# First attention layers of a two-layer transformer tower: scores made a second time with keys on partitions, in place of turning the probabilities

**Profiler page.** The page is one execution under the profiler, slowest core; times in us unless marked ns, Lnnn a source line. Parts: engine busy times, 40 slices in busy tenths (PEclk is TensorE's granted clock), DMA queues, the critical chain, the costliest instruction groups (busy, mean ns, idle before and its releaser), DMA issues. The chain is left out here.

```text
span 1009.2 us, 16071 instructions
## 1 busy us (share of the span) xinstructions
PE 843.3 (84%) x5560; PEld 574.4 (57%) x5561; DVE 606.4 (60%) x1743; ACT 359.5 (36%) x992; POOL 186.2 (18%) x227
## 2 busy tenths in 40 slices
PE   5687988988989889889879889888685769999992
PEld 4445756746756656657557567456262446666661
DVE  1458678667686766885775886755635324444444
ACT  1224414415325224333234244152221425555550
POOL 2001312211212103013013122122120710000044
PEclk9679999988999989999989999988786979999995
DMA  9600000010000010000000000000353611111134
GB/s 381 225 15 1 2 6 1 1 36 1 1 6 1 2 35 2 6 1 1 23 14 2 5 1 1 6 1 2 136 244 111 238 50 42 52 42 42 52 100 120
DMA packets 25224, 50.69 MB, mean 50 GB/s; under 512 B 4678, under 2 KB 21164, under 8 KB 23612
## 3 DMA queue, kind: packets, MB, share of 16 engines
q1 hardware_dynamic: 19724, 39.36, 11.1%
q0 software_dynamic: 3840, 4.49, 1.7%
q10 hardware_dynamic: 1584, 5.83, 1.6%
HBM read 37.61 MB, written 12.03 MB: 49 GB/s over the span
## 5 line engine op out<-in xcount | busy, mean ns | idle before, releaser
L1358 PE MATMUL ps<-arena,xsT 128*128 (+1 forms) x264 | 127.1, 606 | 0.2 <-DVE xsT L1519 0.2
L406 PE MATMUL ps<-arena,xT 128*119 128x256 f32 (+4 forms) x360 | 96.4, 395 | 23.8 <-ACT xT L709 15.0
L709 ACT ACTIVATE xT<-ps 128x238 f32<-128x238 f32 x70 | 25.7, 368 | 233.6 <-PE ps L397 233.6
L880 POOL TENSOR_TENSOR rstd<-ve,roots 119x1 f32<-119x1 f32 (+1 forms) x60 | 34.5, 575 | 298.4 <-DVE ve L954 298.4
L406 PEld LDWEIGHTS ps<-arena,xT 128*119 128x119 f32 (+1 forms) x360 | 60.6, 207 | 50.1 <-ACT xT L709 21.0
L521 PE MATMUL ps<-arena,xT 128*119 128x512 f32 (+1 forms) x160 | 84.0, 663 | 0.0
L1358 PEld LDWEIGHTS ps<-arena,xsT 128*128 128x128 f32 x264 | 48.9, 196 | 36.3 <-issue 34.7
L1373 PE MATMUL ps<-arena,hmT 128*128 (+1 forms) x264 | 64.3, 387 | 0.7 <-ACT hmT L1440 0.7
L1373 PEld LDWEIGHTS ps<-arena,hmT 128*128 128x128 f32 x264 | 51.3, 195 | 22.1 <-issue 15.6
L1035 DVE TENSOR_REDUCE mxh<-ps 119x4 f32<-119x476 f32 (+1 forms) x80 | 48.4, 605 | 24.9 <-PE ps L476 18.3
L744 ACT ACTIVATE arena<-ps,mxh 119x119 f32<-119x119 f32 x160 | 43.2, 406 | 28.9 <-DVE mxh L1037 28.6
(11 more groups left out here) (299 smaller groups left out, 1771.5 us busy)
## 6 DMA issues: line engine op xcount, KB each, us to landing
arena<-in_experts SPq DMA_DIRECT2D x6, 1536.0 KB, 15.2
arena<-in_experts ACTq DMA_DIRECT2D x3, 1536.0 KB, 15.2
arena<-in_l SPq DMA_DIRECT2D x1, 3882.0 KB, 27.2
arena<-in_patches SPq DMA_DIRECT2D x10, 357.0 KB, 3.2
expert_rows<-zeros SPq DMA_DIRECT2D x24, 128.0 KB, 5.1
xs<-expert_rows SPq DMA_DIRECT2D x24, 128.0 KB, 2.1
expert_out<-y SPq DMA_DIRECT2D x24, 128.0 KB, 1.7
arena<-in_l SPq DMA_DIRECT2D x1, 2757.0 KB, 12.5
```

What stands on the lines that cost most here:

```text
L406: last = mm(PS[u][:tk, bank, lo:lo + n], xT[u][:, c * TOK:c * TOK + tk], w[:, c * n:(c + 1) * n], start=(c == 0), stop=(c == KC - 1))
L709: return A(xT[u][:, to * TOK:(to + 2) * TOK], PS[u][:, bank, 0:2 * TOK], ACT.Copy)
L880: G.tensor_tensor(rstd[u][:tk, :], ve[u][:tk, :], roots[:tk, 0:1], ALU.pow).then_inc(rstd_ready[half], 1)
L1358: last = mm(PS[u][:, 1 + p, :], xsT[u][:, c * 128:(c + 1) * 128], view(arena[:], e_at + (p * KC + c) * FF, [1, FF]), start=(c == 0), stop= ...
```

**Old kernel.**

| what | value |
|---|---|
| time, median of three | 1011.41 us |
| profiled execution | 1011.05 us, span 1009.2 us, granted TensorE clock 0.911 |
| TensorE matmul / weight load busy | 843.3 / 574.4 us |
| VectorE / ScalarE / GpSimd busy | 606.4 / 359.5 / 186.2 us |
| maxima, one bank (L1035, VectorE) | x80, mean 605 ns |
| exponential, one head (L744, ScalarE) | x160 and x160, mean 406 and 374 ns |
| last 264 us (second phase), TensorE busy | 214.3 us |

**Computes.**

```python
x -> patches (64 images, 17 tokens each, 256 wide, float32)
x = x_norm + L0_attn(x_norm)          # 16 heads of 16, softmax over the 17 tokens of an image
# L0_attn
logits = einsum('bhqd,bhkd->bhqk', q, k) * scale
attn   = softmax(logits, axis=-1)
values = einsum('bhqk,bhkd->bhqd', attn, v);  out = values @ W_out.T + b_out
# L0_ffn: the same kind of attention with rotated q and k and a causal mask, then 2 of 8 experts
scores = where(causal, einsum('bqhd,bkhd->bhqk', q, k) * scale, -inf)
attn   = softmax(scores, axis=-1);  ctx = einsum('bhqk,bkhd->bqhd', attn, v)
x1 = layer_norm(x + ctx @ out_w.T + out_b, ln1);  out = layer_norm(x1 + moe(x1), ln2)
# second layer: gated linear attention with 4 routed memories, then an 8-expert feed-forward
```

**Patch.** Both attentions of the first layer. The scores with queries on partitions are now used for the maxima alone (one VectorE instruction over all four banks). TensorE turns the maxima, ScalarE copies them, and TensorE makes the scores again with keys on partitions: turned mask, one product per head, and one product per head that subtracts the head's maximum (`minus_head` against the turned maxima). ScalarE takes the exponential of a whole bank. The result is already turned and goes into the value products as it is; the sums of the softmax come from products with `ones_by_half`, and ScalarE makes their reciprocals as exp(-ln). The places that set the order of all steps on every engine are new; the number of steps of `back` and `begin` is unchanged.

```diff
...
-           ("headmask", 2),
+           ("headmask", 2), ("ones_by_half", 64), ("minus_head", 4 * TOK),
...
-        "begin": (53, 74.4, 83.5, 105, 105),
 ...
+        "begin": (157.5, 416.9, 441.2, 533.4, 646.3),
+        "front": (-208.7, -118.9, -83.4, -71.5, -51.9, -26.5, -25.1, -4.2, -1.2, 1.9, 1.9, 34.4, 34.4, 50.4, 50.4,
+                  115.2, 136.6, 153.2, 236.9, 274.8, 279.7, 280.6, 280.6, 306.5, 319.9, 413.5),
...
-        mxh = two("mxh", [128, H0])
-        rden = two("rden", [128, H0])
+        mxh = two("score_max", [128, 128])
+        mT = two("score_maxT", [128, TOK])
...
                            view(masks[:], k * TOK, [0, 4], [1, tk]), start=True, stop=False)
+                    strips = [slice(32 * b, 32 * b + 32) for b in range(4)]
                     for c in range(KC):
                         for b in range(4):
-                            strip = slice(32 * b, 32 * b + 32)
                             last = mm(view(PS[u][:tk, b, :], 2 * c * TOK, [TOK, 2], [1, tk]),
-                                      qT[u][strip, c * TOK:c * TOK + tk],
-                                      view(kPT[u][strip], 2 * c * TOK, [TOK, 2], [1, tk]), start=False, stop=(c == KC - 1))
-                            if c == KC - 1:
-                                last.then_inc(scores, 1)
-                    for hf in (0, 1):
+                                      qT[u][strips[b], c * TOK:c * TOK + tk],
+                                      view(kPT[u][strips[b]], 2 * c * TOK, [TOK, 2], [1, tk]), start=False, stop=(c == KC - 1))
+                    last.then_inc(scores, 1)
+                    mask_turned = view(masks[:], 2 * k * TOK, [0, 4], [1, tk])
+                    yield
+                    pe.wait_ge(maxed, nth(i, k, 2, u))
+                    tp(PS[u][:, 3, 0:tk], mxh[u][:tk, :], C["turner"][:tk, :tk]).then_inc(max_turned, 1)
+                    for b in range(3):
+                        mm(view(PS[u][:tk, b, :], 0, [TOK, 4], [1, tk]), identb[:, :tk], mask_turned, start=True, stop=False)
+                    yield
+                    pe.wait_ge(max_copied, nth(i, k, 2, u))
+                    mm(view(PS[u][:tk, 3, :], 0, [TOK, 4], [1, tk]), identb[:, :tk], mask_turned, start=True, stop=False)
+                    for j in range(4):
+                        for b in range(4):
+                            mm(PS[u][:tk, b, j * TOK:j * TOK + tk], kPT[u][strips[b], j * TOK:j * TOK + tk],
+                               qT[u][strips[b], j // 2 * TOK:j // 2 * TOK + tk], start=False, stop=False)
+                    for j in range(4):
+                        for b in range(4):
+                            last = mm(PS[u][:tk, b, j * TOK:j * TOK + tk], C["minus_head"][strips[b], j * TOK:j * TOK + tk],
+                                      mT[u][strips[b], :tk], start=False, stop=(j == 3))
+                    last.then_inc(shifted, 1)
+                    for c in range(KC):
                         yield
-                        for hd in range(8 * hf, 8 * hf + 8):
-                            if hd % 4 == 0:
-                                pe.wait_ge(exped, nth(i, 4 * k + hd // 4, 8, u))
-                            last = tp(PS[u][:tk, hd // 4, (hd % 4) * TOK:(hd % 4) * TOK + tk],
-                                      dA[u][:tk, hd * TOK:hd * TOK + tk], C["turner"][:tk, :tk])
-                        last.then_inc(p_turned, 1)
-                    yield
-                    pe.wait_ge(pt_act, nth(i, k, 2, u))
-                    pe.wait_ge(rden_ready, nth(i, k, 2, u))
-                    for c in range(KC):
-                        last = tp(PS[u][:, 1, c * TOK:c * TOK + tk], rdx[u][:tk, c * 128:(c + 1) * 128], C["turner"][:tk, :tk])
-                    last.then_inc(rden_turned, 1)
-                    yield
-                    pe.wait_ge(pt_dve, nth(i, k, 2, u))
-                    for c in range(KC):
+                        pe.wait_ge(exped, nth(i, 4 * k + 2 * c + 1, 8, u))
+                        for half in (0, 1):
+                            for q in range(4):
+                                hd = 8 * c + 2 * q + half
+                                last = mm(PS[u][32 * q:32 * q + 32, 1, c * TOK:c * TOK + tk], C["ones_by_half"][:tk, half * 32:(half + 1) * 32],
+                                          dA[u][:tk, hd * TOK:hd * TOK + tk], start=(half == 0), stop=(half == 1))
+                        if c == KC - 1:
+                            last.then_inc(rden, 1)
                         for half in (0, 1):
                             for q in range(4):
                                 hd = 8 * c + 2 * q + half
                                 last = mm(PS[u][32 * q:32 * q + 32, 0, c * TOK:c * TOK + tk], vS[u][:tk, hd * 32:(hd + 1) * 32],
-                                          kPT[u][:tk, hd * TOK:hd * TOK + tk], start=(half == 0), stop=(half == 1))
+                                          dA[u][:tk, hd * TOK:hd * TOK + tk], start=(half == 0), stop=(half == 1))
                     last.then_inc(av, 1)
                     yield
...
             def front(u, i):
                 tk = tokens(u, i)
+                own = Steps(act, own_f["act"])
                 for k in (0, 1):
                     if k == 1:
                         yield
@@ -736,21 +747,20 @@
                         yield
                         copy_turn(u, "f", nth(i, 1, TF, u), bank=0, to=2).then_inc(turn_copied["f"], 1)
                         yield from copy_q(u, tk, i, 1)
+                    yield
+                    act.wait_ge(max_turned, nth(i, k, 2, u))
+                    A(mT[u][:, :tk], PS[u][:, 3, 0:tk], ACT.Copy).then_inc(max_copied, 1)
                     for b in range(4):
-
                         yield
-                        act.wait_ge(maxed, nth(i, 4 * k + b, 8, u))
-                        for hd in range(4 * b, 4 * b + 4):
-                            last = A(dA[u][:tk, hd * TOK:hd * TOK + tk], PS[u][:tk, hd // 4, (hd % 4) * TOK:(hd % 4) * TOK + tk],
-                                     ACT.Exp, scale=float(D0) ** -0.5, bias=mxh[u][:tk, hd:hd + 1])
-                        last.then_inc(exped, 1)
-                    yield
-                    act.wait_ge(p_turned, nth(i, 2 * k, 4, u))
-                    turned_heads = [512, 2], [TOK, 4], [1, tk]
-                    A(view(kPT[u][:tk], 0, [4 * TOK, 2], [TOK, 4], [1, tk]), view(PS[u][:tk, 0, :], 0, *turned_heads), ACT.Copy).then_inc(pt_act, 1)
-                    yield
-                    act.wait_ge(rden_turned, nth(i, k, 2, u))
-                    A(rdT[u][:], PS[u][:, 1, 0:2 * TOK], ACT.Copy).then_inc(rden_copied, 1)
+                        act.wait_ge(shifted, nth(i, k, 2, u))
+                        A(view(dA[u][:tk], 4 * b * TOK, [TOK, 4], [1, tk]), view(PS[u][:tk, b, :], 0, [TOK, 4], [1, tk]),
+                          ACT.Exp, scale=float(D0) ** -0.5).then_inc(exped, 1)
+                    yield
+                    act.wait_ge(rden, nth(i, k, 2, u))
+                    rd = view(rdT[u][:], 0, [TOK, KC], [1, tk])
+                    own.mark(A(rd, view(PS[u][:, 1, :], 0, [TOK, KC], [1, tk]), ACT.Ln))
+                    own.wait()
+                    A(rd, rd, ACT.Exp, scale=-1.0).then_inc(rden_copied, 1)
                 yield
                 copy_turn(u, "f", nth(i, 2, TF, u)).then_inc(turn_copied["f"], 1)
                 yield
@@ -758,6 +768,7 @@
                 yield
                 act.wait_ge(c_turned, nth(i, 0, 1, u))
                 A(cT[u][:NE0, :], PS[u][:NE0, 0, 128:128 + TOK], ACT.Copy).then_inc(c_copied, 1)
+                own.end()
...
                     if k == 1:
                         yield from copy_v(u, tk, i, 1)
                         yield from split_keys(u, tk, i, 1)
-                    for b in range(4):
-
-                        yield
-                        dve.wait_ge(scores, nth(i, 4 * k + b, 8, u))
-                        m = mxh[u][:tk, 4 * b:4 * b + 4]
-                        mark(V.tensor_reduce(m, view(PS[u][:tk, b, :], 0, [TOK, 4], [1, tk]), AX.X, ALU.max))
-                        wait()
-                        TS(m, m, -float(D0) ** -0.5, None, ALU.mult).then_inc(maxed, 1)
-                    for b in range(4):
-                        yield
-                        dve.wait_ge(exped, nth(i, 4 * k + b, 8, u))
-                        mark(V.tensor_reduce(rden[u][:tk, 4 * b:4 * b + 4], view(dA[u][:tk], 4 * b * TOK, [TOK, 4], [1, tk]), AX.X, ALU.add))
-                    wait()
-                    mark(V.reciprocal(rden[u][:tk, :], rden[u][:tk, :]))
-                    wait()
-                    V.tensor_copy(view(rdx[u][:tk], 0, [D0, H0], [1, D0]), view(rden[u][:tk], 0, [1, H0], [0, D0])).then_inc(rden_ready, 1)
-                    yield
-                    dve.wait_ge(p_turned, nth(i, 2 * k + 1, 4, u))
-                    V.tensor_copy(view(kPT[u][:tk], 8 * TOK, [4 * TOK, 2], [TOK, 4], [1, tk]),
```

(55 more changed lines are left out.)

**Effect.** The edit cost 3.4% of the run time.

The changed kernel takes 1046.35 us (median of four, 1045.13 to 1047.73); the kernel before takes 1010.38 us beside it. The ratio is 1.0343, 95% interval 1.0322 to 1.0364.

What follows compares the result with a forecast made beforehand. The prediction took TensorE as the busiest engine in the first phase, where the change acts: 1011 + 13 us of added TensorE work - 28 us of idle time won = 996, say 997 us, range 970 to 1028.

Steps and rivals of the forecast that it cites:

- TensorE is the busiest engine, so its own work counts nearly in full: First phase, 50 to 690 us: TensorE works 556.6 of 640 us, so its added or removed work counts nearly in full.
- TensorE's added 3.2 us less 2.5 us gone: Each attention pass: masks, scores, shifts, sums and one turn added, probability and reciprocal turns gone; plus 0.7 us, 13 in all.
- a third of TensorE's 83 us of idle time goes: First phase: lighter VectorE and ScalarE let the other half's norms, masks and expert sums come earlier; minus 28 us.
- The wait that the forecast named: First phase: TensorE's loads stood 32.8 us waiting for normalized rows, the kind of wait expected to shrink.
- The strongest way to the other side: Attention: wide maximum, turn, copy and shift form an uncovered chain, no idle time won, 13 us paid; 1026 us; slower 0.28.
- The orders, which the forecast left unpriced: New order of steps on the engines: noted as new, with no profile row to price them, so no size given.
- The second phase stays as it is: The phase after the first, where the change does not act: no change in time claimed.

**Why the prediction was wrong.**

**The outcome.** The change was forecast to bring the kernel from 1011 to 997 us; it took it to 1046 us. The main cause: TensorE bounds the first phase, and the change gives it more work, 3.4 us for each group of 119 tokens where the forecast had 1.4. Over nine full groups that is about 31 us, against 36 us by which the kernel became slower. Net, the profile puts all of the 36 us on TensorE: busy 35.3 us more in the first phase, idle 0.7 us more. Two runs bear the work out: 3.0 us a group of extra products put into the old kernel made it 2.7% slower, and taking 1.9 us a group of real ones (those that subtract the maxima) out of the changed kernel brought it from 3.4% to 1.4% above the old time, though over four groups only 7.5 of the 10.3 us that came back were the products, as the clock and the idle time moved as well. Of the 49 us between forecast and measurement, the idle time that was not won is 28 and the work that was priced too low about 18. The 3 us that are left fit the lower clock, as told below.

**TensorE is the busiest engine, so its own work counts nearly in full: right.** Of TensorE time added to the old kernel, 82% came out as time (10.1 of 12.2 us in four groups).

**TensorE's added 3.2 us less 2.5 us gone, plus 0.7 us for each of the 18 full attention passes, 13 us in all: the step that failed on the side of the work, about 31 us.** From start to start the timeline has 3.8 us added and 2.1 us gone, plus 1.7 us a pass. The forecast divided a group's busy time by its count and took the quotient for one product, but a float32 product leaves two records: 16 column sums (the products that make the softmax's sums) are 32 records. So the column sums were put at 0.6 us and took 0.87; the narrow scores and the shifts were put at 1.3 together and took 1.9. The turns leave one record each, so no such factor made up for it on the side of what goes; they were put at 139 ns, from a group's busy time over its count, and stood 104 ns apart. The four masks, put at 1.2 us, took 0.9.

**VectorE and ScalarE save, and a third of TensorE's 83 us of idle time goes, minus 28 us: the step that failed by most.** VectorE did become lighter by 64 us and ScalarE by 46 us in the first phase. In four steady groups TensorE's idle time fell only from 37.1 to 33.2 us, 1.0 us a group, and over the whole phase not at all (125.2 us before, 125.9 us after). The wait that the forecast named, TensorE's loads for normalized rows, did not shrink: 32.8 us before (100 to 680 us), and after, from 100 to 715 us:

```profile
PEld ps L397 <- DVE xn L970: 33.3, 16, 3.4
```

Where TensorE's idle time stands in the four groups, changed kernel:

```profile
PE ps L397 <- DVE xn L970: 13.1, 8, 2.9
...
PE ps L397 <- DVE arena L1068: 2.8, 2, 1.4
PE ps L397 <- DVE area L1068: 2.8, 2, 1.4
...
PE ps L483 <- DVE score_max L1044: 1.7, 4, 0.4
PE ps L541 <- ACT cT L770: 1.4, 4, 0.3
```

And kernel before:

```profile
PE ps L397 <- DVE xn L958: 9.9, 4, 3.3
...
PE ps L406 <- DVE xT L1053: 3.3, 4, 0.8
PE ps L397 <- DVE xa L966: 2.7, 4, 0.7
```

The waits for norms (L958 and L966 before, L970 after) are 12.6 and 13.1 us, although VectorE is 27 us less busy in these groups. Waits of 11.6 us did go, among them the one for the scaled values (L1053). But 8.7 us of new ones came: for a rotation (L1068, 5.6 us), for the maximum (L1044, 1.7 us) and for a copy of the expert weights (L770, 1.4 us).

**The strongest way to the other side, a serial chain that nothing covers, 1026 us: right that the chain costs, wrong in how.** Scores, one VectorE maximum of 2.14 us, its turn, its copy and the shift do cost time: with the chain taken out and every TensorE instruction kept, the kernel stood 1.1% above the old one in place of 3.4%. But TensorE stood idle just as long with it as without it, 33 us in four groups. What changed is how fast it works: the granted clock of that stretch was 0.93 with the chain and 0.96 without, and the same 2590 records took 267.2 and 257.1 us. With only the maximum cut from 2.14 to 0.65 us it was again 257.1 us, and the kernel stood 1.2% above the old one. TensorE's clock stood at half for 41.0 of the 300.4 us of the changed kernel, and for 20.5 of 290.2 us in either of these two runs. In the kernel before it was 30.7 of 286.7 us. So leaving out the chain gives back more clock time than the change had cost, and the 27 us that it returned and the 31 us of added work do not exclude each other. In the changed kernel the clock stood at half, 1.2 GHz, over the six patch products that begin each of the four groups, and they took 4.54 us; without the chain it stood at 2.4 GHz over them in three of the four groups and they took 2.86 us. Ahead of them, TensorE waited 0.42 us for the maximum and then 1.11 us for a norm in the changed kernel; without the chain the 0.42 us were gone and the 1.11 us stood, in the group in which the clock fell as in the others. Which of its idle moments lets the clock fall was not isolated. The Trainium skill (TensorE: Matmul & The Clock Gate, What's actually happening) says that TensorE's default state is throttled and that activity releases it, at either 1.2 or 2.4 GHz; the patch products agree on the two levels, with a granted clock of 0.50 over them in one kernel and 1.00 in the other.

So the account of a steady group is: 71.7 us before; plus 3.4 us of TensorE work; plus about 1.0 us because the clock was lower; minus 1.0 us of idle time; 75.1 us after. The 1.0 us of the clock is what is left of the busy time, which rose by 4.4 us a group (267.16 - 249.62 over four groups); counted directly, 10.3 us more at half clock cost about 5.1 us in four groups, 1.3 us a group. Without the chain the same account has plus 3.4 us of work, minus 1.3 us by the clock and minus 1.0 us of idle time, 72.8 us, and 72.6 us were measured. The experiments that each gave back 2% or more overlap: all of them also raised the clock. Taking out work and chain together was not tried.

**The orders, which the forecast left unpriced.** Going back to the old ones does not help: the new operations in the old order took 1097.7 us, 8.6% above the old kernel, and the old operations in the new order took 1157.2 us, 14.5% above it. Neither run separates what the new order has of the 36 us, so that share stays open. It is not free. VectorE's instructions lie differently against GpSimd's now, and some became more than four times as long, which is told below; one of them stands in the chain that ends in the 1.4 us waits for L1068 above, 5.6 us in four groups, where the kernel before has at most 0.4 us.

**The second phase stays as it is: right.** The last 242 us, from the last product of the first phase on, are within 1 us of before: 1045.9 - 804 against 1009.2 - 768.

**What to carry to other kernels.**

On the engine that bounds a stage, price every added instruction by the distance between starts in the timeline, and first divide a group's count by the number of operations in the code: a float32 product left two records here, and the net work was taken at less than half of its size. Work taken from an engine that is not the bound is worth only the waits that it ends last, and those must be named one by one; a share of the idle time is no estimate, and here the one wait that had been named did not move (32.8 and 33.3 us). A chain that TensorE hardly waits for can still cost 2% through the granted clock, so compare busy time for the same number of records and not idle time alone, and count the time at half clock in the kernel before as well.

**What was not expected of the hardware.**

**The clock can cost more than the waits do.** Over four groups TensorE's idle time was equal to 0.1 us in two kernels, 33.2 and 33.1 us, and its busy time for the same work differed by 10.1 of 267.2 us. Only one VectorE instruction in each attention pass had become shorter, from 2.14 to 0.65 us. TensorE's clock stood at half for 41.0 us in one and 20.5 us in the other.

**A GpSimd instruction holds VectorE up.** In the changed kernel, groups by form of VectorE, and the timeline where it happens:

```profile
L1171 DVE TENSOR_TENSOR arena<-arena,k_mem 128x378 f32<-128x378 f32 x10 | 10.1, 1010 | 0.0
...
L970 DVE TENSOR_SCALAR xa<-h,mv,rstd 119x256 f32<-119x256 f32 x9 | 8.9, 988 | 4.2 <-POOL rstd L892 4.2
L1063 DVE TENSOR_TENSOR arena<-xa,arena 119x256 f32<-119x256 f32 x5 | 8.3, 1663 | 0.2
```

```profile
331.99 0.98 POOL L927 TENSOR_TENSOR area<-q_shared,arena 128x476 f32<-128x476 f32 x1
332.05 1.06 DVE L970 TENSOR_SCALAR xa<-h,mv,rstd 119x256 f32<-119x256 f32 x1 [0.44 <-POOL rstd L892]
332.93 1.91 POOL L931 TENSOR_TENSOR area<-q_mem,arena 128x1008 f32<-128x1008 f32 x1
333.15 1.97 DVE L1063 TENSOR_TENSOR arena<-xa,arena 119x256 f32<-119x256 f32 x1
```

The same instructions in the kernel before:

```profile
L1175 DVE TENSOR_TENSOR arena<-arena,k_mem 128x378 f32<-128x378 f32 x10 | 5.4, 544 | 0.0
...
L958 DVE TENSOR_SCALAR xa<-h,mv,rstd 119x256 f32<-119x256 f32 x9 | 3.7, 413 | 5.9 <-POOL rstd L880 5.9
...
L1067 DVE TENSOR_TENSOR arena<-xa,arena 119x256 f32<-119x256 f32 x5 | 2.1, 427 | 0.2
```

An instruction of 0.43 us took 1.66 or 1.97 us when a GpSimd instruction that had started first ran beside it. The order of the steps decides it, not the attention's operations: the first of the three takes a mean of 545 ns with the new operations in the old order and 1011 ns with the old operations in the new order. The Trainium skill (SBUF — State Buffer, Who interferes with whom) says that a VectorE instruction with two SBUF inputs contends with a GpSimd instruction that reads SBUF, that the port pair they share is an exclusive lock, and that the order of issue decides which of the two waits. The timeline agrees for the rotation (L1063): it started 0.2 us behind the GpSimd instruction beside it and ended 0.3 us after it. That is a little less than the 0.43 us that it takes alone, so a part of it seems to have run alongside. The subtraction (L970), with one tensor input, was held up too, to 0.1 us after its neighbour.
